# Running a finished tile's first two network layers inside the second edge gather, in one slot per batch

### What does this kernel compute?

```python
x = x + L0_gnn(layernorm(x))       # mean over incoming edges, dense layer
x = x + L0_ffn(layernorm(x))       # 8 experts, top 2
x = x + L1_gnn(layernorm(x))       # 8 heads, attention over incoming edges:
    e = alpha_src[row] + alpha_dst[col]; e_exp = exp(e - segment_max(e, col)[col])
    out = segment_sum(e_exp / (segment_sum(e_exp)[col] + 1e-16) * x_proj[row], col)
x = x + L1_ffn(layernorm(x))       # the last stage:
    shared = relu(relu(x@sW1+sb1)@sW2+sb2)@sW3+sb3          # 256 -> 256 -> 128 -> 256
    h_e    = relu(relu(x@eW1[e]+eb1[e])@eW2[e]+eb2[e])      # 4 experts, 256 -> 128 -> 64
    all_e  = h_e@eW3[e]+eb3[e]                              # 64 -> 256
    topw   = softmax(top2(softmax(x@gW+gb)))
    out    = shared + sum over the top 2 of topw * all_e
```

### Which lines change?

From batch 4 on every batch has a slot. The slot divides a completed tile's sums, adds the residual (written to memory beforehand and read back by DMA), normalizes and transposes it, and runs the gate product, the first layers of the shared network and of the four experts, and the second layers of the slot before. The hidden values go to memory. TensorE does the next batch's score transposes first, then the slot, then the items. Tiles that are not yet done when the 46 slots are over go through a loop behind the gather. The last stage computes all gate weights at once, then reads the hidden values and does only the gate spreading, the third layers and the store. `SHARE` goes from 6 to 4, so VectorE scales twelve chunks of sixteen. The PSUM banks of the items go from four to three.

```diff
-            SHARE = 6
+            SHARE = 4
-                BANK, BANKS = 512, 4
+                BANK, BANKS = 512, 3
...
                         # sync
+                        def x_in(u, first=False):
+                            tile = slot_of(sp, u)
...
+                            sp.dma_start(XI, x2_tiles[tile].rearrange("a p d -> p (a d)")).then_inc(s_xi, 16)
+                        def hidden_out(n):
+                            tile = slot_of(sp, n - 1)
+                            sp.wait_ge(s_r2, n * N2)
+                            sp.dma_start(hidden_tiles[tile].rearrange("a p d -> p (a d)"), ST).then_inc(s_st, 16)
...
                         # tensor
+                        def turn_in(u, first=False):
+                            pe.wait_ge(s_in, u + 1)
+                            if not first:
+                                pe.wait_ge(s_r1, u * N1)
+                            for m in range(KD):
+                                tr = nc.tensor.transpose(pX[:, m * P:(m + 1) * P], INX[:, m * P:(m + 1) * P], ident[:])
+                            tr.then_inc(s_turned, 1)
+                        def first_layers(u, first=False):
+                            pe.wait_ge(s_ht, u + 1)
+                            for m in range(KD):
+                                nc.tensor.matmul(GATE, HX[:, m * P:(m + 1) * P], gW[:, m, :], start=(m == 0),
+                                                 stop=(m == KD - 1))
+                            expert_one(2, pX[:, 0:P])
+                            expert_one(3, pX[:, P:2 * P]).then_inc(s_l1, 1)
+                            if not first:
+                                pe.wait_ge(s_r2, u * N2)
+                            for b in range(HS):
+                                for m in range(KD):
+                                    nc.tensor.matmul(pY[:, b * P:(b + 1) * P], sW1[:, m, b * P:(b + 1) * P],
+                                                     HX[:, m * P:(m + 1) * P], start=(m == 0), stop=(m == KD - 1))
+                            expert_one(0, pY[:, 2 * P:3 * P])
+                            expert_one(1, pY[:, 3 * P:4 * P]).then_inc(s_l1, 1)
+                        def second_layers(n):
+                            pe.wait_ge(s_r1, n * N1)
...
+                        def slot_before(u):
...
+                            if u >= 0:
+                                turn_in(u, u == 0)
+                            if u >= 1:
+                                second_layers(u)
+                        def slot_after(u):
+                            if u >= 0:
+                                first_layers(u, u == 0)
                         def batch(b, k, i, before, ahead):
...
                             if ahead:
                                 turn_scores(b + 1, k + 1)
+                            slot_before(b - 1 - SLOT0)
+                            slot_after(b - 1 - SLOT0)
                             pe.sem_inc(s_seen, 1)
                             if before:
                                 items(pairs_before, b - 1)
...
                         # scalar
+                        def slot_h(u, first=False):
+                            act.wait_ge(s_turned, u + 1)
...
+                            nc.scalar.activation(HX, pX[:, 0:D], ACT.Copy).then_inc(s_ht, 1)
+                        def root(u):
+                            act.wait_ge(s_var, u + 1)
+                            loc.link(nc.scalar.activation(rs, mv[:, 1:2], ACT.Ln, bias=eps[:, 0:1]))
+                            nc.scalar.activation(rs, rs, ACT.Exp, scale=-0.5).then_inc(s_rs, 1)
...
+                            slot_early(b - 1 - SLOT0)       # slot_h and the second layers' Relu
                             act.wait_ge(s_exp, b + 1)
                             for q in range((k + 1) * BC - SHARE, (k + 1) * BC):
+                                if q == (k + 1) * BC - SHARE + 2:
+                                    slot_late(b - 1 - SLOT0)   # the first layers' Relu
...
+                            if b >= SLOT0:
+                                root(b - SLOT0)
                             loc.restart()
                             if before:
                                 items(pairs_before)
...
                         # vector
+                        def slot(u, merged, first=False):
+                            tile = slot_of(dve, u)
+                            dve.wait_ge(s_merged, merged)
...
+                            loc.link(nc.vector.tensor_scalar(RS, sums[:, :, HC], 1e-16, None, ALU.add))
+                            loc.link(nc.vector.reciprocal(RS, RS))
+                            loc.link(nc.vector.tensor_tensor(T1.rearrange("p (h c) -> p h c", c=HC), sums[:, :, 0:HC],
+                                                             RS.unsqueeze(2).to_broadcast([P, HEADS, HC]), ALU.mult))
+                            dve.wait_ge(s_xi, u * 16 + 16)
+                            loc.link(nc.vector.tensor_tensor(x3, XI, T1, ALU.add))
+                            dve.sem_inc(s_xr, 1)
+                            loc.link(nc.vector.bn_stats(st6, x3))
+                            loc.link(nc.vector.bn_aggr(mv, st6))
+                            dve.sem_inc(s_var, 1)
+                            loc.restart()
+                        def slot_in(u, first=False):
...
+                            dve.wait_ge(s_rs, u + 1)
...
+                            nc.vector.tensor_scalar(INX, x3, mv[:, 0:1], rs[:, 0:1], ALU.subtract, ALU.mult)\
+                                .then_inc(s_in, 1)
...
                             pairs_before = scans(b + 1, pairs_of) if ahead else pairs_of()
+                            if b >= SLOT0:
+                                slot(b - SLOT0, pairs_before[0] * 2 + BANKS, b == SLOT0)
                             if before:
                                 items(pairs_before)
+                            if b >= SLOT0:
+                                slot_in(b - SLOT0, b == SLOT0)
...
                     # the last stage, tensor
+                        turn_gates(0)
+                        turn_gates(1)
+                        spread_gates(0)
+                        for t in range(NT):
+                            if t + 2 < NT:
+                                turn_gates(t + 2)
+                            if t + 1 < NT:
+                                spread_gates(t + 1)
+                            third_layers(t)
```

More of the change, by code:

```diff
@@ L7 @@
+import math
 from contextlib import ExitStack
@@ L1697, in build, with of_x @@
             RB = R // z.BS
-            SHARE = 6
+            SHARE = 4
             PAIR_STEPS = 12
             NR = GR + HEADS + 1
+            FE = a["eb3"].shape[0]
+            H1, H2, HS = a["eb1"].shape[0], a["eb2"].shape[0], a["sb1"].shape[1]
+            PAIRS = FE // 2
+            GK = 9 * FE
+            KB = GK + 3
+            NLOAD = 21
+            assert H1 == P and FE == 4 and 2 * H2 == P and KB <= 64 and HID3 == (1 + PAIRS) * P
+            Xf = X[:].rearrange("p t d -> p (t d)")
+            taken = []
+            def of_x(*dims):
+                n = math.prod(dims)
+                at = sum(taken)
+                taken.append(n + -n % 8)
+                assert sum(taken) <= NT * D
+                return Xf[:, at:at + n]
+            sW1 = of_x(KD, HS * P).rearrange("p (k n) -> p k n", k=KD)
+            sW2 = of_x(HS, P).rearrange("p (k n) -> p k n", k=HS)
+            sW3 = of_x(D)
+            eW1 = of_x(KD, FE * H1).rearrange("p (k n) -> p k n", k=KD)
+            eW2 = of_x(FE, H2).rearrange("p (e n) -> p e n", e=FE)
+            eW3 = of_x(PAIRS, D).rearrange("p (q n) -> p q n", q=PAIRS)
+            gW = of_x(KD, FE).rearrange("p (k n) -> p k n", k=KD)
+            gb, sb1, sb2, eb1, eb2 = of_x(FE), of_x(HS), of_x(1), of_x(FE), of_x(FE)
+            eb2p = of_x(PAIRS)
+            SC = of_x(NT + 1, FE).rearrange("p (t e) -> p t e", e=FE)
+            XI, T1, INX, HX = of_x(D), of_x(D), of_x(D), of_x(D)
+            S1 = of_x(HS, P).rearrange("p (b n) -> p b n", b=HS)
+            E1 = of_x(FE, P).rearrange("p (e n) -> p e n", e=FE)
+            ST = of_x(HID3)
+            RS, st6, mv, rs = of_x(HEADS), of_x(6), of_x(2), of_x(1)
+            eps = rstd
+            braw = of_x(3, D).rearrange("p (j n) -> p j n", j=3)[0:KB]
+            dig, who = of_x(3)[0:KB], of_x(FE)[0:KB]
+            sb, ps, sem = make(late)
+            ident_b = sb("ident_b", [P, P], BF16)
+            pick = sb("pick", [P, PAIRS, 2, H2], BF16)
+            BT = sb("BT", [P, D], BF16)
             with ExitStack() as ctx:
@@ L1721, in build @@
                 iota_p = iota_bank[:, 0:P]
+                pX = ps("pX9", [P, 512])
+                pY = ps("pY9", [P, 512])
+                GATE = pX[:, D:D + FE]
+                s_x2 = sem("s_x29")
+                s_w11 = sem("s_w119")
+                s_xi = sem("s_xi9")
+                s_xr = sem("s_xr9")
+                s_var = sem("s_var9")
```

(163 more changed lines are left out.)

520 lines of the change are left out of this document (201 added, 319 removed).

### What does the profiler show before the change?

One profiled execution on the slowest core, in us unless ns is written; L12 is line 12 of the kernel. 1 busy time (PEld: TensorE's weight loads), 2 busy tenths in 40 slices (PEclk: granted clock), 3 DMA queues, 4 the chain that ended last, 5 costly groups with the idle time before them and its releaser, 6 DMA issues. The chain is left out here.

```text
span 3469.7 us, 54568 instructions
## 1 busy us (share of the span) xinstructions
PE 2724.2 (79%) x12865; PEld 2232.6 (64%) x12866; DVE 1663.6 (48%) x4453; ACT 1175.3 (34%) x4242; POOL 1717.3 (49%) x1812
## 2 busy tenths in 40 slices
PE   1677788888886699999999554677776777667999
PEld 1556666666664588888888443555555555546998
DVE  5233445454546311111111465777777777766552
ACT  4000000000001122222222255566555665543565
POOL 2777777777771122222222127777777777710000
PEclk8898888898987799999999786888888888877999
DMA  6333333333331222212212354444444444310000
GB/s 211 105 105 112 115 110 110 109 111 111 109 111 37 79 86 65 91 68 90 93 67 86 107 168 111 110 110 109 110 109 110 110 110 110 105 43 10 21 23 25
DMA packets 157913, 328.20 MB, mean 95 GB/s; under 512 B 40279, under 2 KB 95640, under 8 KB 153608
## 3 DMA queue, kind: packets, MB, share of 16 engines
q0 software_dynamic: 85824, 236.38, 24.3%
q1 hardware_dynamic: 56444, 76.49, 6.6%
q10 hardware_dynamic: 15468, 13.35, 1.2%
HBM read 286.32 MB, written 41.86 MB: 95 GB/s over the span
## 5 line engine op out<-in xcount | busy, mean ns | idle before, releaser
L611 POOL DMA_INDIRECT G<-g_rows,srcT x784 | 741.7, 946 | 369.4 <-issue 229.4
L611 POOL DMA_INDIRECT G<-h_rows,srcT x784 | 752.0, 959 | 238.7 <-issue 237.8
L1798 PE MATMUL pS<-G,O 128*128 x2336 | 654.9, 447 | 37.6 <-issue 28.9
L804 PE MATMUL pS<-G,O 128*128 x2336 | 567.6, 407 | 123.5 <-SPq L791 74.9
L1798 PEld LDWEIGHTS pS<-G,O 128*128 128x128 f32 x2336 | 508.2, 220 | 185.1 <-issue 59.2
L804 PEld LDWEIGHTS pS<-G,O 128*128 128x128 f32 x2336 | 474.4, 205 | 213.2 <-issue 135.2
L1867 ACT ACTIVATE G<-G 128x32 f32<-128x32 f32 x2352 | 503.2, 307 | 0.0
L1465 ACT ACTIVATE HE<-pH,b1s 128x256 f32<-128x256 f32 x432 | 204.9, 474 | 584.2 <-PE pH L1427 584.2
L1427 PE MATMUL pH<-XT,w1s 128*128 128x256 f32 x1728 | 384.1, 381 | 1.8 <-SPq L1398 1.8
L1437 PE MATMUL pY<-w2s,HE 128*128 128x256 f32 x1728 | 381.9, 379 | 0.0
L1356 POOL DMA_INDIRECT y_rows<-YE,yidx x108 | 109.3, 1012 | 528.2 <-DVE YE L1492 511.8
(11 more groups left out here) (331 smaller groups left out, 3189.2 us busy)
## 6 DMA issues: line engine op xcount, KB each, us to landing
w1s<-in_W_dram SPq DMA_DIRECT2D x16, 1024.0 KB, 5.0
w2s<-in_W_dram SPq DMA_DIRECT2D x16, 1024.0 KB, 7.8
G<-h_rows,srcT POOLq DMA_INDIRECT x784, 2.8
Y<-y_rows SPq DMA_DIRECT2D x49, 256.0 KB, 4.3
G<-g_rows,srcT POOLq DMA_INDIRECT x784, 2.8
g_rows<-OUT SPq DMA_DIRECT2D x49, 132.0 KB, 2.3
h_rows<-ACC SPq DMA_DIRECT2D x7, 896.0 KB, 4.1
out_dram<-X SPq DMA_DIRECT2D x48, 128.0 KB
```

What stands on the lines that cost most here:

```text
L611: pool.indirect_dma_start(out=G[:, c % (ring * Q), 0:width], out_offset=None, in_=rows, in_offset=bass.IndirectOffsetOnAxis(ap=srcT[:, c:c ...
L804: mm = nc.tensor.matmul(pS[k][:, 0:W], O[:, k, q, :], G[:, bass.ds((s % R0) * Q + q, 1), :].rearrange("p a d -> p (a d)"), start=(q == 0), ...
L1798: mm = nc.tensor.matmul(pS[:, bass.ds((w % BANKS) * BANK, NR)], O[:, k, q, :], G[:, bass.ds((s % R) * Q + q, 1), 0:NR].rearrange("p a d -> ...
```

### How fast was the old version?

| what | value |
|---|---|
| time, median of 3 | 3468.11 us (3467.67 to 3469.57) |
| the profiled execution | 3471.46 us, span 3469.7 us |
| PE, DVE, ACT, POOL busy | 79%, 48%, 34%, 49% |
| POOL issuing the 784 indirect loads of the second gather | 741.7 us |
| last product of the second gather (L1798) | between 3100 and 3110 us |
| granted TensorE clock, whole span | 0.879 |

### Faster or slower?

The kernel now needs 0.87% more time.

The changed kernel takes 3500.6 us (3495.78 to 3501.25, 4 runs) against 3468.84 us (3467.67 to 3471.83): 1.0087 times as long, 95% interval 1.0070 to 1.0105. It is 32 us slower; 94 us faster was forecast.

What follows compares the result with a forecast made beforehand. GpSimd was taken to pace the gather before and TensorE the last stage; with slots, VectorE's 21.4 us and the engines' waits gave 22.5 us a batch. 3468 - 190 + 95 = 3373 us; predicted 3375, range 3295 to 3450.

Steps and rivals of the forecast that it cites:

- GpSimd's 20.4 us a batch: Second gather before the change: GpSimd sets the pace, sixteen indirect loads of 1.27 us each, nearly no wait for buffers.
- 170 us from the last item product to the end: Last stage after the change: third layers, gates, left-over tiles, fill and drain take about 170 us instead of 361, 190 saved.
- the batch at 22.5 us: Gather batch with a slot: 22.5 us instead of 20.4, so 46 slots cost about 95 us.
- the ring in which the engines wait for each other: Gather batch: TensorE's slot waits for VectorE's normalized tile, made behind the last merge; VectorE's merges wait for products behind that slot.
- strongest way to slower: Gather: clock stays at 0.83, nothing overlaps, a batch takes over 24.6 us; at 25, about 3490 us; slower 0.05.
- The clock: TensorE in the gather: a busier engine is granted a clock above 0.83, shortening the 4.5 us items so the slot fits.
- the 5.6 forecast: TensorE's work entering each gather batch with the slot: about 5.6 us.
- 21.4 us of work and waits: VectorE in a gather batch: 15.3 us busy, some 2.3 of other idle time and 3.8 of added work, above GpSimd's 20.4.
- ScalarE's table loads: ScalarE in the slot: perhaps two table loads a slot beside 3.9 us of Relu and root; it stays off the end.
- The two chunks moved to VectorE: Gather batch: the two chunks moved add 0.6 us to VectorE's work.

### Why was the prediction wrong?

The main cause: the four engines go through every batch in fixed orders and wait for each other, and TensorE's part of the new slot stands in series in that round, ahead of the items (the one-hot products of the gather). In the mean over 700 us, from the score transposes to the first item TensorE took 9.13 us a batch instead of 1.68; the items themselves took 2.17 us less, and its wait for the next scores stayed at 5.19 us, 5.46 before. So its round went from 20.6 to 25.6 us, and the gather, from the first to the last start of an item product, from 992 to 1229 us. That is 237 us lost, against 211 won in the last stage.

- What paces the gather before. GpSimd's 20.4 us a batch was right: its loads followed each other, with 6.7 us in 200 of waits for a free buffer. But TensorE's round had hardly any slack beside it. ScalarE's waits for gathered rows, the only wait in this round for something outside it, were 27.0 us in 34 batches, 0.8 us each. So little of what a slot adds to the round could be absorbed. Eighteen extra transposes in TensorE's wait, 2.2 us a batch, changed nothing in the kernel before (ratio 1.0001): work in that wait was free, and the slot isn't in it.
- The last stage. 170 us from the last item product to the end, and 190 saved, were forecast; 151.9 us and 211 were measured. That term was right in kind and 20 us too careful.
- The step that failed: the batch at 22.5 us. It was found by setting each engine's busy time against GpSimd's 20.4 us, VectorE's 21.4 us being the longest, with one more us for the ring in which the engines wait for each other. The ring is not a correction but the sum. Of TensorE's 5 us of idle time a batch none could take the slot, since the slot needs the normalized tile, which comes at the same moment as the scores that end this wait (2618.77 and 2617.83 us in one batch). The batch took 25.2 us (444 loads in 700 us), and the 46 slots cost 237 us, 5.2 each, where 95 us were forecast. The forecast had this outcome as its strongest way to slower, the clock staying at 0.83 and a ring with nothing overlapped, 25 us a batch and about 3490 us, and gave slower as a whole a chance of 0.05. It also put TensorE at 14.8 us busy a batch and ScalarE at 11.7; the 200 us row it names gives 15.1 and 12.2, which changes nothing in the sum.
- The clock. It was to rise with a busier engine and fell, from 0.83 to 0.80. TensorE still idles 5 us in each batch. Its granted clock falls to 0.50 (1.2 GHz) by the end of that time and gets 1.00 (2.4 GHz) back only towards the end of the slot's passes. The Trainium skill, "TensorE: Matmul & The Clock Gate", section "What's actually happening", describes these two levels, the lower one for an idle engine; the trace agrees. But the half clock is a toll paid once a batch, whoever comes first: the slot's passes, summed group by group, took 9.2 us instead of the 5.6 forecast, and the items, at 448 ns a product before, took 394. TensorE's added time, 5.6 us by the forecast and 5.5 measured, came out right by luck, by two misses that cancel. With eighteen idle transposes in the changed kernel's wait the clock rose to 0.87 and the gather shrank by 12 us only.
- VectorE. 21.4 us of work and waits a batch were forecast. With most of TensorE's slot passes left out the batch took 24.4 us, VectorE waiting for products only 0.4 us in 700. The sum had counted as spare the 2.7 us a batch that the trace labels as a wait for products; with no such wait left, 2.6 us a batch still passed before its one-hots. So VectorE's round is 24.4 us, a second ring of nearly the same length. It doesn't hold the changed kernel: with 3.3 us of it left out and all of TensorE's slot kept, the gather took 1225.0 us instead of 1229.2, and VectorE waited for products 146.0 us in 700 instead of 52.1.
- How much the runs show. VectorE's slot work left out gave 4 us of gather, most of TensorE's slot passes 44, both 68 of the 237. Of the remaining 169, about 149 are what an almost empty slot still takes on TensorE ahead of the items: 3.2 us more between the score transposes and the first item (4.87 against 1.64 in one batch), for two transposes, a copy on ScalarE, three products and the waits between. The half clock is back on the items there too. This share is read from the trace; no run took the slot's handshakes out alone.
- Off the path, as forecast: ScalarE's table loads. Without them the gather was 1230.6 us. The two chunks moved to VectorE and the PSUM bank given up were not it either, as far as the kernel before shows: with these two changes alone it gave a ratio of 0.9992.

Moving the slot behind the items, where TensorE idles, made the kernel take 3647.85 us: the slot's first layers then waited 140.3 us in 700 for a copy that ScalarE makes only behind its work for the items. How much a good placement would gain stays open.

### What carries over to other kernels?

Before filling idle time on one engine, ask what ends that idle time and whether the new work's input is there sooner; if both come from the same place in the round, the work is added to the round nearly in full. When several in-order engines hand a batch round, add up one lap of the ring from a timeline instead of comparing busy times, and look for slack where an engine waits for the outside (here 0.8 us for gathered rows). A wait labelled with another engine can hide a fixed cost: it stays when that engine is made quick.

### What did the runs show of the hardware?

- An Ln followed by an Exp, each on a 128x1 tile, had two table loads of 1.28 us in every slot (2500 to 2700 us of the changed kernel):

```profile
L2078 ACT ACT_TABLE_LOAD x8 | 10.3, 1283 | 0.8
L2079 ACT ACT_TABLE_LOAD x8 | 10.3, 1283 | 0.1
```

  The Trainium skill, "ScalarE: Activation LUTs", section "Table sets: the hidden batching unit", has one set with both functions and counts one load for this pair; here every Ln and every Exp behind it had its own. The duration is the one that its section "What ACT_TABLE_LOAD costs" states for the load itself.
- A stretch of products of any kind behind the wait pays the half clock once: in one batch two items took 9.59 us where they came first, 7.47 where the slot did.
